# A fused embedding, gated attention and expert kernel: chunk sums on another engine, and a new order of work

### What does this kernel compute?

```
h  = base[x] + lora_A[x] @ lora_B
xn = layernorm(h)
q, k, v, g = xn @ Wq, xn @ Wk, xn @ Wv, xn @ Wg
gk = log_sigmoid(xn @ gk_w1 @ gk_w2 + gk_b2) / 16
b  = cumsum of gk inside chunks of 64 tokens
gated linear attention: q * exp(b), k * exp(-b), causal, with a state carried over the 2 chunks
h  = h + (rmsnorm(o) * g_norm * silu(g)) @ Wo
expert e (16 positions of every sequence, e = 0..7), on layernorm(h):
h  = h + (silu(x @ w1[e]) * (x @ w3[e])) @ w2[e]        (256 -> 704 -> 256)
```

### Which lines change?

The chunk sums are made by a masked scan along the tokens on VectorE; for this, the low-rank gate matmuls write their result with the gate dimensions in the partitions. The two halves of `gk_w1` lie side by side in a tile `wr`, so that the first low-rank product takes 4 matmuls in place of 6. The steps of all engines are reordered. The second residual goes to a tile `h2` of its own, and its scaling is done on GpSimd, as is the splitting of the first expert's w2. The last down block multiplies by 128 rows of `e_lo` in place of 64. Tiles are declared in another order; the tokens of a sequence are stored in another order inside the chunk, and the host code is changed to match.

```diff
+SCAN = S + 2
+RW = BLK + RANK
+LK = 3 * BLK + RANK + 1
 TABLE_LN_EXP, TABLE_SILU = 6, 18
...
         def x2_view(x2, j):
 
-            return x2[:, :].rearrange("p (e kt i j) -> p kt e i j", e=E, kt=2 * KT, i=POS)[:, :, :, :, bass.ds(j, 1)].rearrange(
-                "p kt e i j -> p kt e (i j)")
+
+            return x2[:, :].rearrange("p (e k j n) -> p k e j n", e=E, k=KT, n=2 * POS)[:, :, :, bass.ds(j, 1), :].rearrange(
...
             def store_h2(j):
                 sp.wait_ge(h2_done, j + 1)
-                sp.dma_start(scratch[:, :, bass.ds(j, 1), :].rearrange("t p j d -> p t (j d)"),
-                             Hres[:, bass.ds(j * 2, 2), :]).then_inc(h2_stored, 16)
...
+                for t in range(2):
+                    sp.dma_start(scratch[:, bass.ds(j, 1), t, :, :].rearrange("e o i d -> e (o i) d"),
+                                 h2[:, t, :]).then_inc(h2_stored, 16)
+
...
+                cols = first2(c)
+                pool.wait_ge(w2_hi_done, c + 1)
+                nc.gpsimd.tensor_tensor(e_lo[:, cols], raw[0][:, cols], e_hi[:, cols].bitcast(f32),
+                                        ALU.subtract).then_inc(w2_lo_done, 1)
...
+            def second_normed(j):
+                need(pool, xt2_done, j)
+                wait_apart(pool, rstd2_done, j + 1, pool_passed)
+                for t in range(2):
+                    last = nc.gpsimd.tensor_scalar(
+                        xn2[:, t, :], h2[:, t, :], mv2[:, t, 0:1], rstd2[:, t:t + 1], ALU.subtract, ALU.mult)
+                last.then_inc(xn2_done, 1)
...
+                en, bk, cc = i + 1, i - 1, i - 2
+                if on(cc):
+                    second_rstd(cc)
+                    second_normed(cc)
+                if on(bk):
+                    head_scales(bk, 0)
+                if on(en):
+                    first_rstd(en)
+                if on(bk):
+                    head_scales(bk, 1)
+                if on(en):
+                    gather(en + 1)
                 if first_chunk(i):
...
+            def decays(j):
+                act.wait_ge(scan_done, j + 1)
+                need(act, qg_done, j)
+                need(act, kg_done, j)
+                sums = gk[:, :].rearrange("p (b h n) -> p b h n", h=2, n=CHUNK + 1)[:, :, :, 0:CHUNK]
+                factors = e_qk[:, :, :, :].rearrange("p (b h) w n -> p b (h w) n", h=2)
+                nc.scalar.activation(factors[:, :, 1:3, :], sums, ACT.Exp, scale=1.0 / GATE_NORM).then_inc(epos_done, 1)
+                nc.scalar.activation(factors[:, :, 0::3, :], sums, ACT.Exp, scale=-1.0 / GATE_NORM).then_inc(eneg_done, 1)
...
+                if on(fw):
                     log_sigmoid(fw)
+                    if opened(fw):
+                        v_copy(fw, 0)
                 if on(bk):
                     square(bk, 0)
+                    if not late(fw):
+                        square(bk, 1)
+                if on(fw):
+                    decays(fw)
+                if late(fw):
+                    square(bk, 1)
+                if on(fw) and not opened(fw):
+                    v_copy(fw, 0)
                 if on(cc):
                     x2_high(cc)
-                if on(fw) and not late(fw):
-                    log_sigmoid(fw)
+                table_set(TABLE_SILU)
+                if not late(fw):
+                    silu(fw, 0)
+                v_copy(fw, 1)
                 if on(bk):
-                    square(bk, 1)
-                if on(fw):
-                    v_copy(fw, 0)
-                if on(bk) and not late(fw):
                     o_high(bk, 0)
-                if on(fw):
-                    j = fw
-                    act.wait_ge(cum_done, j + 1)
-                    need(act, qg_done, j)
-                    nc.scalar.activation(e_pos[:, :, :].rearrange("p k n -> p (k n)"), cum_ps[:, :], ACT.Exp).then_inc(epos_done, 1)
-                    need(act, kg_done, j)
-                    nc.scalar.activation(e_neg[:, :, :].rearrange("p k n -> p (k n)"), cum_ps[:, :], ACT.Exp, scale=-1.0).then_inc(eneg_done, 1)
-                if late(fw):
-                    v_copy(fw, 1)
-                    o_high(bk, 0)
-                    table_set(TABLE_SILU)
-                else:
-                    table_set(TABLE_SILU)
-                    silu(fw, 0)
...
             def log_sigmoid(j):
                 dve.wait_ge(ln_done, j + 1)
-                need(dve, cum_done, j)
-                nc.vector.scalar_tensor_tensor(gk[:, :, :].rearrange("p a b -> p (a b)"), z_ps[:, :], 0.0,
-                                               lsig[:, :], ALU.min, ALU.subtract).then_inc(gk_done, 1)
+                need(dve, eneg_done, j)
+                nc.vector.scalar_tensor_tensor(gk[:, :].rearrange("p (b n) -> p b n", n=SCAN)[:, :, 1:1 + S],
+                                               z_ps[:, :].rearrange("p (b n) -> p b n", n=S), 0.0,
+                                               lsig[:, :].rearrange("p (b n) -> p b n", n=S),
+                                               ALU.min, ALU.subtract).then_inc(gk_done, 1)
+
+            def running_sums(j):
+
+                dve.wait_ge(consts, 9)
+                wait_apart(dve, gk_done, j + 1, dve_passed)
+                nc.vector.tensor_tensor_scan(gk[:, :], keep[:, :], gk[:, :], 0.0, ALU.mult, ALU.add).then_inc(scan_done, 1)
...
             def second_residual(j):
                 dve.wait_ge(wo_done, j + 1)
-                rows = Hres[:, bass.ds(2 * j, 2), :]
-                nc.vector.tensor_tensor(rows, rows, wo_ps[:, :].rearrange("p (t d) -> p t d", t=2), ALU.add).then_inc(h2_done, 1)
+                need(dve, h2_stored, 2 * 16 * j)
+                need(dve, xn2_done, j)
+                nc.vector.tensor_tensor(h2[:, :, :], Hres[:, bass.ds(2 * j, 2), :],
+                                        wo_ps[:, :].rearrange("p (t d) -> p t d", t=2), ALU.add).then_inc(h2_done, 1)
...
+                if opened(fw):
+                    first_residual(en)
+                    first_norm(en)
+                log_sigmoid(fw)
+                running_sums(fw)
                 if late(fw):
-                    log_sigmoid(fw)
+                    gated_qk(fw)
+                if on(en) and not opened(fw):
+                    first_residual(en)
                 if on(bk):
                     sums(bk, 0)
+                if on(en) and not opened(fw):
+                    first_norm(en)
+                if on(bk):
+                    sums(bk, 1)
+                    gated(bk, 0)
                 if on(cc):
                     x2_low(cc)
-                if late(fw):
-                    sums(bk, 1)
...
+                if on(en):
                     j = en
                     dve.wait_ge(rstd_done, j + 1)
                     need(dve, xt_done, j)
-                    normed(xn, Hres, j, mv, rstd, xn_done)
-                    if on(bk):
-                        o_low(bk, 0)
-                        gated(bk, 1)
+                    normed(xn, Hres, 2 * j, mv, rstd, xn_done)
+                if on(bk):
+                    gated(bk, 1)
+                    o_low(bk, 0)
+                if not late(fw):
                     gated_qk(fw)
...
-            COL_Q, COL_K, COL_G, COL_V = RANK, RANK + D, RANK + 2 * D, RANK + 2 * D + NV
+            COL_Q, COL_K, COL_G, COL_V = 0, D, 2 * D, 2 * D + NV
...
-                    last = mm(z_ps[:, t * D:(t + 1) * D], lr_x[0:LK, 1, t * S:(t + 1) * S], lr_w[0:LK, 1, :],
+                for m in range(KT):
+                    last = mm(z_ps[:, m * PT:(m + 1) * PT], lr_w[0:LK, 1, m * P:(m + 1) * P], lr_x[0:LK, 1, :],
...
-                    last = split_mm(lr_ps[:, 1, :], weights(0, RANK), tokens(0, PT))
+                    if opened(j):
+                        pe.wait_ge(wr_done, 2)
+                    for k in range(KT):
+                        mm(lr_ps[:, 1, :], wr[:, k, :], x_hi[:, k, :], start=k == 0, stop=False)
+                        last = mm(lr_ps[:, 1, :], wr[:, k, :], x_lo[:, k, :], start=False, stop=k == KT - 1)
                     if opened(fw):
                         last = rank_of_next()
                     last.then_inc(lrx_done, 1)
+                if on(cc):
+                    output_projection(cc, 1).then_inc(wo_done, 1)
+                if on(fw):
+                    j = fw
+                    if not opened(fw):
...
+                if opened(fw):
+                    gates(fw)
                 if on(en):
                     lora()
-
-                if late(fw):
-                    gates(fw)
                 if on(bk):
                     values(bk, 0)
+                    values(bk, 1)
+                v_proj(fw, 0)
                 if on(cc):
                     xt2(cc)
-                if on(fw) and not late(fw):
-                    gates(fw)
-                if on(fw):
-                    j = fw
-                    if not on(bk):
-                        v_proj(fw, 0)
-                    if not late(fw):
```

(129 more changed lines are left out.)

186 lines of the change are left out of this document (73 added, 113 removed).

### Where does the old version spend its time?

The page is one execution under the profiler, slowest core; times in us unless marked ns, Lnnn a source line. Parts: engine busy times, 40 slices in busy tenths (PEclk is TensorE's granted clock), DMA queues, the critical chain, the costliest instruction groups (busy, mean ns, idle before and its releaser), DMA issues.

```text
span 276.5 us, 6203 instructions
## 1 busy us (share of the span) xinstructions
PE 265.4 (96%) x2012; PEld 242.3 (88%) x2012; DVE 218.2 (79%) x455; ACT 179.7 (65%) x358; POOL 113.6 (41%) x143
## 2 busy tenths in 40 slices
PE   6699999999999999999999999999999999999994
PEld 6587888979889889899898888999999999999993
DVE  3677677887878887977877787499999999899852
ACT  3477465974884767749758532577867776776731
POOL 5204052353361351543413133456666557556400
PEclk9999999999999999999999999999999999999998
DMA  4684802103011021021010013834948567550211
GB/s 123 175 325 152 301 31 41 40 1 78 2 28 52 0 40 38 0 40 38 0 40 0 2 38 105 333 121 128 315 160 281 181 228 215 188 185 0 77 39 38
DMA packets 11491, 28.91 MB, mean 105 GB/s; under 512 B 1392, under 2 KB 6000, under 8 KB 11472
## 3 DMA queue, kind: packets, MB, share of 16 engines
q1 hardware_dynamic: 10704, 26.44, 27.8%
q0 software_dynamic: 768, 2.23, 4.5%
HBM read 24.47 MB, written 4.19 MB: 104 GB/s over the span
## 4 chain that ended last, share of the span: by engine, by line
PE 79%; issue 5%; DVE 4%; ACT 3%; POOL 1%; DVEq 0%; POOLq 0%
PE bank L1021 18%; PE bank L1023 17%; PE bank L1022 17%; PE bank L1307 5%; PE bank L1306 5%; PE bank L1074 4%; PE bank L1309 3%; PE bank L1123 3%; PE bank L1103 3%; PE bank L1234 2%; PE bank L1157 1%; PE bank L1062 1%; DVE og L764 1%; ACT x_hi L495 1%; PE bank L1111 1%
## 5 line engine op out<-in xcount | busy, mean ns | idle before, releaser
L484 POOL TENSOR_TENSOR e_lo<-raw,e_hi 128x512 fp32r<-128x512 f32 (+1 forms) x42 | 54.0, 1292 | 35.6 <-ACT e_hi L495 35.5
L1021 PE MATMUL bank<-x_hi,e_hi 128*128 (+1 forms) x176 | 49.9, 283 | 0.4 <-DVE x_lo L962 0.4
L1023 PE MATMUL bank<-x_hi,e_lo 128*128 (+1 forms) x176 | 49.0, 278 | 0.0
L1022 PE MATMUL bank<-x_lo,e_hi 128*128 (+1 forms) x176 | 48.9, 278 | 0.0
L495 ACT ACTIVATE e_hi<-raw 128x512 fp32r<-128x512 f32 (+2 forms) x96 | 46.9, 494 | 0.2
L999 DVE TENSOR_TENSOR o_lo<-og,o_hi 128x256 fp32r<-128x256 f32 x40 | 33.8, 845 | 5.6 <-ACT o_hi L495 4.3
L1021 PEld LDWEIGHTS bank<-x_hi,e_hi 128*128 128x128 f32 x176 | 33.1, 188 | 1.5 <-DVE x_lo L962 0.6
L1022 PEld LDWEIGHTS bank<-x_lo,e_hi 128*128 128x128 f32 x176 | 33.1, 188 | 0.0
L1023 PEld LDWEIGHTS bank<-x_hi,e_lo 128*128 128x128 f32 x176 | 33.1, 188 | 0.0
L495 ACT ACTIVATE o_hi<-og 128x256 fp32r<-128x256 f32 (+1 forms) x48 | 20.1, 419 | 18.9 <-DVE og L991 18.7
L970 DVE TENSOR_TENSOR e_lo<-raw,e_hi 128x256 fp32r<-128x256 f32 (+1 forms) x42 | 29.6, 704 | 0.0
(11 more groups left out here) (120 smaller groups left out, 686.6 us busy)
## 6 DMA issues: line engine op xcount, KB each, us to landing
raw<-w SPq DMA_DIRECT2D x16, 768.0 KB, 5.8
raw<-w SPq DMA_DIRECT2D x8, 640.0 KB, 5.4
scratch<-Hres SPq DMA_DIRECT2D x8, 256.0 KB, 2.1
sg<-scratch SPq DMA_DIRECT2D x8, 256.0 KB, 4.6
out<-v_sb SPq DMA_DIRECT2D x8, 256.0 KB, 2.9
raw<-w_attn SPq DMA_DIRECT2D x2, 512.0 KB, 4.8
raw<-w_attn SPq DMA_DIRECT2D x1, 528.0 KB, 4.8
raw<-w_o SPq DMA_DIRECT2D x1, 512.0 KB, 4.1
```

Source lines behind the costliest of these rows:

```text
L484: nc.gpsimd.tensor_tensor(e_lo[:, a:a + n], raw[1 - s][:, a:a + n], e_hi[:, a:a + n].bitcast(f32), ALU.subtract).then_inc(w13_lo_done, 1)
L1021: mm(out, wh, xh, start=k == 0, stop=False)
L1022: mm(out, wh, xl, start=False, stop=False)
L1023: last = mm(out, wl, xh, start=False, stop=k == n - 1)
```

### What were the times without the change?

| what | value |
|---|---|
| profiled execution: its own time | 278.69 us |
| its span on the core | 276.5 us |
| busy, share of the span: PE, DVE, ACT, POOL | 96%, 79%, 65%, 41% |
| granted TensorE clock, mean | 0.997 |
| 75 to 90 us (attention): busy PE, DVE, ACT, POOL | 15.00, 12.41, 9.59, 5.83 us of 15 |
| 200 to 270 us (experts): busy PE, DVE, ACT, POOL | 70.00, 61.97, 48.76, 38.14 us of 70 |
| matmuls in 200 to 270 us | 564 |
| chunk sums, PE L1234, 22 to 133 us | 56 matmuls |

### What did the forecast say?

PE was taken to bound both the attention steps and the experts. The terms summed as 278.3 + 8 - 1.3 + 3 - 6 = 282 us; with the last step least sure, the forecast was 281 us, range 274 to 287.

### What happened to the run time?

New time over old: 1.099, so slower.

The changed kernel takes 306.11 us (median of 4 runs, 304.87 to 309.33), the kernel before 278.86 us in the same comparison: 1.099 times as long, 95% interval 1.089 to 1.109. It is slower by 27.3 us. The profiled execution of the changed kernel is the slowest of its four (309.33 us, span 307.6 us).

The account below looks back on a forecast made before the run.

Parts of the forecast that it names:

- The hole: Ahead of the gates, PE stands idle for the low half of `lr_x`, about 3.0 us in each step from the third on.
- steps 2 to 6 get longer by 1.6 us each, 8 us: Middle attention steps: PE's idle time for `lr_x`, about 3.0 us, less 1.4 us of removed work, lengthens each step.
- PE work taken out: Attention steps on PE: chunk sums (1.07 us) and two of six rank matmuls (0.23 us) go, 1.4 us a step.
- The step before these: Step 1 of the attention stage: it was to gain 1.3 us.
- The last step: Last attention step: v copied after the decays, both output gates ahead of the last values, about 3 us later; least sure term.
- The experts: Expert stage: four matmul slots per expert shrink by 0.2 us each, 6 us gained for eight experts.
- The strongest way to the other side: Attention steps: DVE reaches `lr_x` without holding PE; 1.4 us times 7 and the experts' 6 give 263 us.
- The scan: Attention steps on DVE: estimated at 0.7 us from DVE's other passes over 512 columns, fitting beside PE.

### Why the forecast named the cause and put its cost too low

**What cost the time.** The forecast was 281 us, 2.7 us more than before; 306.1 us were measured, 27.3 us more. The cause is an order of work across two queues: PE was told to do the gates directly after the second half of the output projection, while on VectorE the last operand of the gates, the low half of `lr_x`, still stood behind the residual and the statistics that wait for that projection. PE was idle for 3.35 us in a step. Moving that one VectorE instruction ahead of the residual took the kernel from 306.1 to 283.4 us, against 278.4 us before the change: 22.7 of 27.8 us (21 to 26 by the single runs). The converse holds too: moving only the gates forward in the old kernel made it 301.0 us, 22.7 us slower, with no other part of the change in it.

**The hole was forecast well.** About 3.0 us a step were forecast, from the old trace: the residual began at 85.28 us, and `lr_x` was done at 88.07 us, behind the projection of which the last matmul began at 84.82. Measured were 3.34 to 3.35 us idle in four of the five middle steps, and 2.83 us in the first of them.

**The step that failed: "steps 2 to 6 get longer by 1.6 us each, 8 us".** Counted from one pair's scores to the next, these five steps got longer by 24.7 us together, 4.9 us each. The profiles divide it so:

| term, five steps together | forecast, us | measured, us |
|---|---|---|
| waiting for `lr_x`, ahead of the gates | +15 | +16.2 |
| matmuls at the lower clock | 0 | +8.3 |
| waiting for the gathered rows, ahead of the rank matmuls | 0 | +5.8 |
| PE work taken out | -7 | -5.6 |

The measured work taken out is PE's busy time before less that in the kernel with `lr_x` moved, both at full clock; the clock's row is what is left of the 24.7 us, and agrees with the 8.2 us of the run named below. Three terms were wrong.

- The hole was charged with its own length only. In the step that was looked at, the granted clock falls behind it to 0.51 for 3.5 us, the lower of TensorE's two levels, and the 24 matmuls of q and k take 4.36 us in place of 2.86. With the hole filled by 14 matmuls a step whose result nobody reads, the gates as late as before, the clock stayed at 1.00 and the kernel took 297.9 us: 8.2 us of the loss are the clock's. The trace of before couldn't show it: its mean clock was 0.997, and past its opening PE never waited for more than 0.55 us. But an idle PE was the forecast's own main term, and what the clock does after idle time was not asked. The Trainium skill (TensorE: Matmul & The Clock Gate, section "Why this matters for your kernels") warns of idle gaps between bursts of matmuls for this reason. The traces agree: the clock was at its lower level behind each hole of 2.66 to 3.35 us of the changed kernel.
- The rank matmuls, and ahead of them the transposes of the rows gathered for the next pair, now stand ahead of the output projection's second half, 1.4 us earlier. GpSimd's last issue of the gather ended at 119.83 us, and PE read the rows at 122.60, after 0.69 us idle; before, the issue ended at 100.65 and PE read at 103.8 without a wait. The forecast put nothing for this. With PE's old order put back in the changed kernel (291.7 us), the projection ahead of them, the wait fell to 1.8 us in the whole kernel, from 6.9 us. GpSimd's scaling of the second norm shares in it: with `lr_x` moved and the scaling back on VectorE the wait was 0.5 to 1.2 us a step, with `lr_x` moved alone 1.1 to 1.6 us. The kernel took 281.0 us against 283.4, but the single runs of the two overlap.
- The PE work taken out was put at 1.4 us a step; it is 1.0 to 1.2.

**The step before these (pair 0 in its scores) was to gain 1.3 us; it lost 2.9,** and the opening lost 1.7. The first scores waited 2.04 us for the copy of v (before 0.42), and the gathered rows 1.12 us; the clock was 0.50 from 31 to 36 us, and PE waited 1.49 us more for ScalarE's copies of `lr_x`, since this step too has its gates early. The mean clock of the step was 0.83. With `lr_x` moved alone, the same three waits stood there (2.01, 1.16 and 1.49 us), the clock stayed at 1.00, and the step lost 0.7 us.

**The last step was put at 3 us; with the closing it was 6.4 us** (4.8 and 1.6). The mechanism was the one named, v copied late (2.13 and 0.82 us of waiting for it), but a hole of 2.66 us at the gates and a lower clock (0.91) came on top, and the estimate had left them out for this step. With `lr_x` moved, that hole is gone, and the last step and the closing cost 2.2 us.

**The experts were put at 6 us of gain; they gave 4.6.** An expert takes 11.92 us in place of 12.40, 0.48 us less, where four slots cut by 0.2 would make 0.8. Two slots of that block are still 0.24 and 0.22 us. Why was not tried, and no run has the experts' change alone.

**The strongest way to the other side** was that VectorE reaches `lr_x` without holding PE, with 263 us as its time. An experiment made it so, by moving the instruction: 283.4 us, or 281.0 with the scaling moved too. So even then the change as a whole brings nothing. In the profile of the first of these, the fastest of its runs and 1.7 us longer than the one before, PE's work in steps 2 to 6 is 5.6 us shorter and the experts 4.7 us; the wait for the gathered rows takes 6.4 us in those steps and smaller ones 1.8 us, the opening 0.9 us, the step behind it 0.7, and the last step with the closing 2.2.

**The scan** took 1.24 us a step where 0.7 was estimated. No wait of PE in the changed kernel ends on it; with the gates put back behind the projections of q and k, PE waited 0.8 us a step for the residual that stands behind it on VectorE. The Trainium skill (DVE: opcode table, instruction layouts, handler registers and perf-mode slots, section "Datapath and trigger behaviour") says that the built-in scan runs at half throughput; the trace agrees roughly, 1.24 us for 520 columns beside 0.69 us for VectorE's other passes over 512.

### What carries over to other kernels?

When an instruction is moved forward in one engine's queue, look up each of its operands in the queue of the engine that makes it, and move that one forward too; here one instruction in the wrong place of VectorE's queue cost 22.7 us of 278. Charge an idle gap of TensorE with what comes after it as well: behind gaps of 2.3 to 3.35 us another 1.5 us or more went by the clock, in nearly every step. And when the orders of several queues are changed together, a single one put back alone may wait in a new place (291.7 us with PE's order put back alone), so that the places which belong together are to be tested together.

### What was not expected of the hardware?

- The clock's answer to a gap isn't the same each time: in the old kernel with its gates moved forward, four steps in a row had the same hole of 2.28 to 2.29 us, and three of them ran at a mean clock of 0.93 and took 23.1 to 23.2 us, the fourth at 1.00 and took 21.6 us. The opening and the step behind it show the same, with waits of PE that differ by 0.04 us at most: the clock of this step was 0.83 in the changed kernel and 1.00 in the one with `lr_x` moved. That kernel's runs spread from 279.99 to 285.16 us, with mean clocks of 0.998 to 0.974; that such waits make the spread is likely, but the slower runs were not profiled. Busy times of the step in the changed kernel, then in the one with `lr_x` moved:

```profile
28.83:49.34 20.51, 17.90 (x114) 15.62 (x114) 14.38 (x30) 12.99 (x22) 5.51 (x9) 0.83 0.37 125
```

```profile
28.00:46.32 18.32, 15.67 (x115) 13.64 (x115) 14.14 (x30) 12.95 (x22) 5.50 (x9) 1.00 0.44 140
```

- GpSimd took 2.44 us for the two scalings of 128x256 (3.24 us in the kernel with `lr_x` moved, where VectorE was busy for 3.00 us of the stretch and not 0.41), VectorE 0.71 us: 3.4 times as long at the least. The Trainium skill (Trainium Architecture — The Big Picture, section "The five engines, in one table") puts GpSimd at 2 times for streaming elementwise work; here it is more, and the measurement decides.
- A float32 identity matmul of 128 columns takes two records of 0.11 us, so 0.22 us, which a count of its records as matmuls hides.
